# Softmax sums of the first attention: out of the value matmul instead of a matmul with ones

### What is the reference?

```python
q = q.reshape(b, HEADS, HEAD_DIM, t)      # HEADS 16, HEAD_DIM 8
k = k.reshape(b, HEADS, HEAD_DIM, s)
v = v.reshape(b, HEADS, HEAD_DIM, s)
dot = jnp.einsum('bhdt,bhds->bhts', q, k) / math.sqrt(HEAD_DIM)
mask = target_mask[:, :, :, None] * source_mask[:, :, None, :]
dot = mask * dot - (1.0 - mask) * NEG
amap = jax.nn.softmax(dot, axis=-1) * mask
out = jnp.einsum('bhts,bhds->bhdt', amap, v)
...
x = x + jnp.tanh(g_xattn[0]) * _L0_xattn_ref(_layernorm(x, axis=-1), ctx_2048, ...)
```

### What does the change do?

The ones matmuls and `oz` go. The 8 columns beside the 8 values of a head in `vz` now hold ones instead of zeros, so the sums come out of the value matmul, 8 partitions away from the values. Groups with even r write the first half of bank 6 and groups with odd r the second half, with values and sums at exchanged places. A new product with a 0/1 matrix (`swap_sums`) moves the sums to the partitions of their values, in bank 7, and the reciprocal reads them there. The gate mask is made in two forms, one for each half, and GpSimd joins the halves. Some waits on bank 7 are new.

```diff
         vsb = sb("vsb", [P, 2, P])
-        VW = 4 * (P + D0)
+        VW = 4 * P
         vz = sb("vz", [P, 2, 2, VW])
-        oz = sb("oz", [P, VW])
+        swap_z = sb("swap_z", [P, 2, P])
+        slot_of = sb("slot_of", [P, 2])
+        gate_odd = sb("gate_odd", [P, NB, F])
...
             def attn_out(b):
 
+                pool.wait_ge(S["o_read"], b + 1)
+                if b == 0:
+                    pool.wait_ge(S["gate_ready"], 2)
+                pool.tensor_tensor(y_ffn[:, 0, :], ozs[:, 0:F], gate_mask[:, b, :], ALU.mult)
+                link(pool.tensor_tensor(attn[:, :], ozs[:, F:2 * F], gate_odd[:, b, :], ALU.mult))
+                link(pool.tensor_tensor(attn[:, :], attn[:, :], y_ffn[:, 0, :], ALU.add))
                 pool.wait_ge(S["z_recip"], b + 1)
-                pool.tensor_tensor(attn[:, :], ozs[:, 0:F], recip_z[:, :], ALU.mult).then_inc(S["o_scaled"], 1)
+                pool.tensor_tensor(attn[:, :], attn[:, :], recip_z[:, :], ALU.mult).then_inc(S["o_scaled"], 1)
                 pool.wait_ge(S["o_scaled"], b + 1)
-                if b == 0:
-                    pool.wait_ge(S["gate_ready"], 1)
-                link(pool.tensor_tensor(attn[:, :], attn[:, :], gate_mask[:, b, :], ALU.mult))
                 pool.tensor_tensor(xs[:, b, :], xs[:, b, :], attn[:, :], ALU.add).then_inc(S["x0_ready"], 1)
...
             def recip_sums(b):
-                dve.wait_ge(S["o_read"], b + 1)
-                if b:
-                    dve.wait_ge(S["x0_ready"], b)
-                dve.reciprocal(recip_z[:, :], ozs[:, F:2 * F]).then_inc(S["z_recip"], 1)
+                dve.wait_ge(S["z_ps"], b + 1)
+                if b:
+                    dve.wait_ge(S["o_scaled"], b)
+                dve.reciprocal(recip_z[:, :], PS[:, 7, 0:F]).then_inc(S["z_recip"], 1)
...
-                    if k == 3 and i >= 5:
+                    if i >= 5 and k == (1 if i == LAST else RECIP_AT):
                         recip_sums(i - 5)
...
-                    if k == 8 and 5 <= i < NB + 4:
+                    if k == 12 and 5 <= i < NB + 4:
                         stats_x0(i - 5)
...
             def project_v(b):
                 pe.wait_ge(S["m_rows"], b + 1)
+                if b >= 2:
+                    pe.wait_ge(S["z_recip"], b - 1)
...
-                for what in range(2):
-                    for j in range(4):
-                        w = vz[:, b % 2, st, :] if what == 0 else oz[:, :]
-                        c0 = r * P + 32 * j
+                for j in range(4):
+                        w, what, c0 = vz[:, b % 2, st, :], r % 2, r * P + 32 * j
                         p = prob[:, (2 * r + j // 2) % 4, st * 2 * F + (j % 2) * F:st * 2 * F + (j % 2 + 1) * F]
                         mm = pe.matmul(PS[32 * j:32 * j + 32, 6, what * F:(what + 1) * F], w[:, c0:c0 + 32], p,
-                                       start=(g == 0 and what == 0), stop=(g == 7), skip_group_check=True)
+                                       start=(g == 0), stop=(g == 7), skip_group_check=True)
                 mm.then_inc(S["o_ps"], 1)
+
+            def swap_sums(b):
+
+                pe.wait_ge(S["o_read"], b + 1)
+                pe.wait_ge(S["nat_ready"], 2 * min(b + 6, NB))
+                pe.wait_ge(S["m_rows"], min(b + 3, NB))
+                pe.wait_ge(S["v_evac"], min(b + 2, NB))
+                if b == NB - 5:
+                    pe.wait_ge(S["wtotal_ready"], 1)
+                if b == 0:
+                    pe.wait_ge(S["ld_const"], 16 * 9)
+                for w in range(2):
+                    mm = pe.matmul(PS[:, 7, 0:F], swap_z[:, 1 - w, :], ozs[:, (1 - w) * F:(2 - w) * F],
+                                   start=(w == 0), stop=(w == 1))
+                mm.then_inc(S["z_ps"], 1)
 
             def turn_x(b):
                 pe.wait_ge(S["a_round"], b + 1)
                 if b == 0:
                     pe.wait_ge(S["v_evac"], NB)
+                pe.wait_ge(S["z_recip"], NB if b >= NB - 3 else NB - 1)
...
+                    if i >= 5 and u == (0 if i == LAST else Z_PLACE):
+                        swap_sums(i - 5)
                     if 3 <= i < NB + 3 and u == V_PLACE:
                         project_v(i - 3)
```

More of the change, by code:

```diff
@@ L63, in gated_cross_attention_blocks @@
                               "c_head").ap()
+    swap = np.zeros((P, 2, P), np.float32)
+    for c in range(P):
+        swap[c ^ D0, (c // D0) % 2, c] = 1.0
+    c_swap = nc.inline_tensor(swap, "c_swap").ap()
+    c_slot = nc.inline_tensor((np.arange(P)[:, None] // D0 % 2 == np.arange(2)[None]).astype(np.float32), "c_slot").ap()
     c_iota = nc.inline_tensor(np.tile(np.arange(NE, dtype=np.float32), (P, NB)), "c_iota").ap()
@@ L192, in gated_cross_attention_blocks @@
         acc = sb("acc", [P, 2, F])
-        acct = sb("acct", [P, 2, FC, P])
+        acct = nat[:, :].rearrange("p (a c t) -> p a c t", a=2, c=FC)
         yo = sb("yo", [P, 2, F])
@@ L200, in gated_cross_attention_blocks @@
             xn_ready qk_ps v_ps nat_ready hi_ready rest_ready mid_ready v_ready split_chain split_ready stored stacked_even stacked_odd vz_ready
-            s_ps s_max m_parts m_ps m_rows m_stored m_stacked t_ps prob_ready o_ps o_read z_recip o_scaled v_evac x0_ready mv1_ready rstd1
+            s_ps s_max m_parts m_ps m_rows m_stored m_stacked t_ps prob_ready o_ps o_read z_ps z_recip o_scaled v_evac x0_ready mv1_ready rstd1
             dve_chain
@@ L229, in gated_cross_attention_blocks @@
         LAST = NB + 3
-        V_PLACE, MAXIMA_PLACE = 4, 1
+        V_PLACE, MAXIMA_PLACE, Z_PLACE = 4, 1, 2
+        RECIP_AT = 6
         def pair_at(i, u, behind):
@@ L334, in _ @@
                          (g_raw[:, 0:2], bcast(g_xattn, P)), (g_raw[:, 2:4], bcast(g_ffn, P)),
-                         (causal[:, :], c_causal), (head_of[:, :], c_head), (iota_e[:, :], c_iota))
+                         (causal[:, :], c_causal), (swap_z[:, :, :], c_swap), (slot_of[:, :], c_slot), (head_of[:, :], c_head), (iota_e[:, :], c_iota))
                     load("ld_v", (wv[:, :], wv_t), (bv[:, :], bcast(bv_in, P)))
@@ L394, in spread_v @@
                     pool.wait_ge(S["ld_v"], 32)
-                    pool.wait_ge(S["ld_const"], 16 * 7)
+                    pool.wait_ge(S["ld_const"], 16 * 9)
                 pool.tensor_tensor(vsb[:, :, :], vsb[:, :, :], bv[:, :].unsqueeze(1).broadcast_to([P, 2, P]), ALU.add)\
@@ L401, in spread_v @@
                 for st in range(2):
-                    dst = vz[:, b % 2, st, :].rearrange("p (r y) -> p r y", r=4)[:, :, 0:P]\
-                        .rearrange("p r (j y) -> p r j y", j=4)[:, :, :, 0:D0]
+                    whole = vz[:, b % 2, st, :]
+                    dst = bass.AP(whole.tensor, whole.offset, [list(whole.ap[0]), [P + D0, 4], [32, 4], [1, D0]])
                     src = vsb[:, st, :].rearrange("p (j r d) -> p r j d", j=4, r=4)
@@ L580, in _ @@
                 if i == 2:
-                    act.wait_ge(S["ld_const"], 16 * 7)
+                    act.wait_ge(S["ld_const"], 16 * 9)
                     act.activation(tg[:, :], g_raw[:, :], ACT.Tanh).then_inc(S["tanh_ready"], 1)
@@ L724, in _ @@
             dve.memset(ones[:, :], 1.0)
[L725 to L728, removed]
             def norm_x(b):
@@ L812, in _ @@
                 stats_of(0, b, "ln_mv")
-            dve.memset(vz[:, :, :, :], 0.0).then_inc(S["zero_v"], 1)
+            link(dve.memset(vz[:, :, :, :], 0.0))
+            for r in range(4):
+                block = vz[:, :, :, r * P:(r + 1) * P].rearrange("p a w y -> p (a w) y")\
+                    .rearrange("p z (j y) -> p z j y", j=4)
+                last = dve.memset(block[:, :, :, D0 * (r ^ 1):D0 * (r ^ 1) + D0], 1.0)
+            last.then_inc(S["zero_v"], 1)
             for i in range(NB + 5):
@@ L834, in _ @@
                 if i == 2:
-                    dve.wait_ge(S["ld_const"], 16 * 7)
+                    dve.wait_ge(S["ld_const"], 16 * 9)
                     dve.tensor_copy(ident_b[:, :], ident[:, :]).then_inc(S["ident_ready"], 1)
@@ L841, in _ @@
                     dve.wait_ge(S["ld_gate"], 16)
-                    dve.tensor_scalar(gate_mask[:, :, :], gate_mask[:, :, :], tg[:, 0:1], None, ALU.mult)\
-                        .then_inc(S["gate_ready"], 1)
+                    dve.tensor_scalar(gate_odd[:, :, :], gate_mask[:, :, :], tg[:, 0:1], slot_of[:, 1:2],
+                                      ALU.mult, ALU.mult).then_inc(S["gate_ready"], 1)
+                    dve.wait_ge(S["gate_ready"], 1)
+                    dve.tensor_scalar(gate_mask[:, :, :], gate_mask[:, :, :], tg[:, 0:1], slot_of[:, 0:1],
+                                      ALU.mult, ALU.mult).then_inc(S["gate_ready"], 1)
             def hidden(b):
@@ L1229, in _ @@
                     up(i)
+                if i == 0:
+                    swap_sums(NB - 1)
                 if i in (2, 3, 4):
```

### What did one profiled run look like?

The page is one execution under the profiler, slowest core; times in us unless marked ns, Lnnn a source line. Parts: engine busy times, 40 slices in busy tenths (PEclk is TensorE's granted clock), DMA queues, the critical chain, the costliest instruction groups (busy, mean ns, idle before and its releaser), DMA issues.

```text
span 387.8 us, 6624 instructions
## 1 busy us (share of the span) xinstructions
PE 322.3 (83%) x2404; PEld 172.0 (44%) x2434; DVE 295.0 (76%) x608; ACT 199.5 (51%) x288; POOL 120.3 (31%) x180
## 2 busy tenths in 40 slices
PE   2257689999999998999658586989999788999994
PEld 1112254444445444444346353556556653444441
DVE  2738755777777879966999868788878478878886
ACT  7212255657586664676546427767674524323231
POOL 2872413151534223442337945233332000000000
PEclk9999689999999999999889989999999999999998
DMA  6478574759387000051000020000000000000000
GB/s 185 163 180 233 134 194 136 185 184 217 103 209 187 11 2 5 4 162 57 2 1 2 0 108 0 2 2 3 2 2 0 2 1 0 15 14 14 15 27 27
DMA packets 34728, 27.04 MB, mean 70 GB/s; under 512 B 2904, under 2 KB 34024, under 8 KB 34440
## 3 DMA queue, kind: packets, MB, share of 16 engines
q1 hardware_dynamic: 34696, 26.62, 24.6%
HBM read 19.14 MB, written 8.20 MB: 70 GB/s over the span
## 4 chain that ended last, share of the span: by engine, by line
PE 53%; DVE 20%; issue 7%; POOL 7%; DMA 6%; ACT 4%; SPq 1%; ACTq 0%; DVEq 0%; POOLq 0%
PE PS L1120 13%; PE PS L1303 12%; PE PS L1103 6%; PE PS L1075 5%; PE PS L1222 4%; DMA maxima<-mrows 3%; DVE m L902 3%; DVE qst L903 3%; DVE recip_z L758 2%; PE PS L1250 2%; PE PS L1346 2%; DMA qk_rows<-parts 2%; DVE amax L860 1%; POOL rstd L376 1%; DVE m L742 1%
## 5 line engine op out<-in xcount | busy, mean ns | idle before, releaser
L742 DVE TENSOR_REDUCE m<-PS 128x2 f32<-128x512 f32 x128 | 84.3, 687 | 34.8 <-PE PS L1075 32.8
L527 ACT ACTIVATE wide<-PS 128x1024 f32<-128x1024 f32 x64 | 65.4, 1023 | 39.1 <-PE PS L1103 38.4
L1075 PE MATMUL PS<-kst,qst 128*128 128x512 bf16 x108 | 46.6, 439 | 9.1 <-DMA kst<-qk_rows 5.1
L1103 PE MATMUL PS<-qst,kst 128*128 128x256 bf16 x256 | 39.0, 276 | 4.7 <-DMA qst<-maxima 3.6
L1120 PE MATMUL PS<-wide,vz 128*32 128x256 f32 x512 | 40.9, 391 | 2.3 <-DVE m L742 1.0
L689 ACT ACTIVATE hr<-hr 128x512 f32<-128x512 f32 x32 | 20.2, 630 | 40.1 <-DVE hr L968 40.1
L1120 PE MATMUL PS<-wide,oz 128*32 128x256 f32 x512 | 39.4, 379 | 0.0
L1222 PE MATMUL PS<-kst,nat 128*128 128x512 f32 x64 | 33.6, 607 | 0.6 <-issue 0.2
L1303 PE MATMUL PS<-w1f,xt 128*128 128x512 f32 x64 | 32.8, 594 | 0.0
L1303 PE MATMUL PS<-w2f,xt 128*128 128x512 f32 x64 | 32.7, 592 | 0.0
L1075 PEld LDWEIGHTS PS<-kst,qst 128*128 128x128 bf16 x128 | 12.4, 98 | 44.0 <-DVE m L742 33.8
(11 more groups left out here) (143 smaller groups left out, 568.6 us busy)
## 6 DMA issues: line engine op xcount, KB each, us to landing
qst<-qk_rows SPq DMA_DIRECT2D x8, 512.0 KB, 4.3
kst<-qk_rows SPq DMA_DIRECT2D x16, 256.0 KB, 5.7
qk_rows<-parts SPq DMA_DIRECT2D x8, 384.0 KB, 2.8
qk_rows<-parts SPq DMA_DIRECT2D x8, 256.0 KB, 3.1
qk_rows<-parts SPq DMA_DIRECT2D x8, 128.0 KB, 3.0
gate_mask<-in_mask_rows SPq DMA_DIRECT2D x1, 1024.0 KB, 8.7
w1f<-in_w_t SPq DMA_DIRECT2D x1, 1024.0 KB, 7.9
w2f<-in_w_t SPq DMA_DIRECT2D x1, 1024.0 KB, 9.7
```

The lines of the kernel that those rows point to most:

```text
L527: act.activation(prob[:, u % 4, :], PS[:, bank:bank + 2, :].rearrange("p a f -> p (a f)"), ACT.Exp, scale=SCALE0).then_inc(S["prob_ready"], 1)
L742: dve.tensor_reduce(m32[:, tt, :, pr], PS[:, k % 2, :].rearrange("p (e s) -> p e s", e=2), AX.X, ALU.max, negate=True).then_inc(S["s_max"], 1)
L1075: pe.matmul(PS[:, k % 2, :], qst[:, z, pr, tt * P:(tt + 1) * P], kst[:, z, pr, :, :].rearrange("p e s -> p (e s)"), start=True, stop=True)\
L1103: mm = pe.matmul(PS[:, 2 + 2 * (u % 2) + st, e * F:(e + 1) * F], kst[:, z, pr, e, st * P:(st + 1) * P], qst[:, z, pr, :], start=True, stop ...
```

### How fast was the old version?

| | value |
|---|---|
| time, median of three runs | 390.31 us |
| profiled execution, its span | 387.8 us |
| TensorE (PE) busy, share of the span | 322.3 us, 83% |
| VectorE (DVE) busy | 295.0 us, 76% |
| ScalarE (ACT) busy | 199.5 us, 51% |
| GpSimd (POOL) busy | 120.3 us, 31% |
| value matmuls `PS<-wide,vz` | 512 records, 40.9 us |
| ones matmuls `PS<-wide,oz` | 512 records, 39.4 us |

### What was predicted before the run?

TensorE was taken to set the pace in the first attention; 32 us of ones products less 7 us of swap left 25 us, of which 11 + 3 = 14 us were expected, giving 376 us, between 368 and 385 us.

### Faster or slower?

Change in run time: -1.4%.

| | before | changed |
|---|---|---|
| time, median of four runs | 389.12 us | 383.45 us |
| lowest to highest | 387.65 to 390.56 | 381.67 to 386.01 |
| profiled execution, span | 387.8 us | 381.5 us |
| TensorE busy | 322.3 us | 305.3 us |
| VectorE busy | 295.0 us | 299.2 us |

The ratio is 0.9864, with a 95% interval of 0.9814 to 0.9913. The change is faster, but by less than half of what was forecast; 383.45 us lies near the upper end of the range of 368 to 385 us.

The account below looks back on a forecast made before the run.

Parts of the forecast that it names:

- GpSimd's added operations: First attention: two more multiplies or adds a batch on GpSimd, which is busy only 7.17 of 17 us.
- 32 us of ones products: First attention, TensorE: dropping the ones half saves 0.5 us a unit, 4.0 us a batch, 32 us over 64 units.
- 7 us for the swap: TensorE: two added fp32 matmuls of 256 columns a batch, 0.86 us a batch and 7 us in all.
- 11 us that would be lost to other limits: The part of TensorE's 25 us not expected back, leaving 14 us, as VectorE's reductions, reciprocal, statistics and quantisation stop TensorE.
- TensorE sets the pace of the kernel before: First attention, 92 to 109 us: TensorE busy 16.12 of 17 us, VectorE 12.71, ScalarE 11.45.
- the same gain for six full batches: First attention: 2.1 us saved in each of six full batches, after 1 us a batch taken off for VectorE.
- The step with the weight quantisation: From 143 to 160 us VectorE is already busy 15.72 of 17 us, so almost nothing comes back.
- the fall of the clock: New waits break up TensorE, its clock drops: a quarter less speed over 100 us, about 396 us; slower by over 1%: 0.04.
- 3 us from the last two iterations: Last two iterations, without reductions: perhaps 0.3 us a unit, some lost to the quantisation of x; 3 us.
- VectorE's reductions as the next limit: A 1.48 us unit against two reductions, 1.37 us, on VectorE: TensorE stops more often, 1 us a batch taken off.

### Why was the prediction right in its direction and wrong in its size?

**What decided the outcome.** The kernel became faster because the ones products are gone: leaving them out alone, for all batches but the first, gave 15.8 us (373.43 us). It became only 5.7 us faster because what was put in their place cost 10.0 us of that again. The swap product's own work on TensorE adds up to 6.9 us (8 times 0.86 us). Leaving the swap product out of the changed kernel gave back 5.3 us (378.16 us). The other 4.7 us stand between that kernel and the removal alone; leaving out the second gate mask and GpSimd's added operations as well shortened the first attention by 2.2 us in the profile, but the median of the whole kernel by only 0.4 us (377.73 us), and the later places of the reciprocal and the statistics and the waits on bank 7, which then remain, were not taken apart further.

**Where the sum was off.** The forecast was 32 us of ones products, less 7 us for the swap, less 11 us that would be lost to other limits: 14 us. Measured, the products were 27.5 us (0.43 instead of 0.5 us a unit), as half of a group of sixteen records does not take half of its 1.00 us: eight take 0.57 us. The additions cost 10.0 us; they had been priced by TensorE's work alone. What is left of 27.5 - 10.0 - 5.7 is 11.8 us for the other limits, near the forecast 11 us in size, but in other places than those it was put down to. So the miss of 8.3 us is 4.5 us of product time that was never there, 3.0 us of additions and 0.8 us of the rest.

**Right: TensorE sets the pace of the kernel before, and its work shrinks.** The value and ones products fell from 1.00 to 0.57 us a unit, and the swap took 0.86 us a batch as priced. GpSimd's added operations are on no wait of size, but for one of 1.5 us for the values of the eighth batch.

**Wrong: the same gain for six full batches.** The forecast took 2.1 us off each of six batches and, with one of them held by the weight quantisation, came to 11 us. Measured from one batch's value projection to the next batch's, which is a step here, were 5.5 us for the four steps in the middle, 1.4 us each, and nothing for the first two together, which took 37.5 us before and after. The step with the weight quantisation, for which nothing was forecast, gained 1.5 us. Of the first two steps the first gained 1.3 us and the second lost 1.4 us. In the second the pass over the gate mask, 1.34 us on VectorE, is there twice, which the forecast did not price at all; TensorE stood still for 2.27 us behind the two passes, and a stretch at 0.68 of the clock followed. That step took 20.3 us, and 17.1 us with one mask and without the swap. The forecast had the fall of the clock as its way to lose, but for a long part of the stage and from other waits; it came for a few microseconds. Its price for that case does not come out of its terms either: a quarter less speed over 100 us costs 25 to 33 us, which on the forecast 376 us gives 401 to 409 us and not 396 us, and no run shows such a loss.

The Trainium skill, "TensorE: Matmul & The Clock Gate", section "HAM oscillation — how this bites in real kernels", says that idle gaps in TensorE's work bring its clock down and that the work behind the gap then pays for it. For this wait the trace agrees: TensorE was busy 2.12 us from 72 to 76 us, and from 76 to 80 us its clock was 0.68; with one mask it was busy 3.17 us and the clock stayed at 1.00. For another it does not: with two weight passes moved, a kernel with the same code up to there, TensorE waited 3.06 us for the maxima, busy 2.28 us from 48 to 52 us, and the clock was 1.00 there and in the 20 us behind. So a wait of this length did not bring the clock down each time, and that the wait for the masks did it is the likely reading, not a shown one.

**Wrong: 3 us from the last two iterations.** The forecast looked at TensorE's units, with no reductions between them. The stretch from the seventh value projection to the feed-forward layer went from 35.7 to 36.7 us instead. VectorE sets it: it runs one queue with the reciprocals, the quantisation of w2 and of seven batches of x, 25.9 us from the sixth reciprocal to the first feed-forward read, with 1.01 us of waits in it. The sixth reciprocal starts at 159.45 us instead of 160.72 us, 1.3 us earlier, although the copy of its sums starts 5.5 us earlier (153.87 instead of 159.38 us). In between it waits 2.83 us for the swap, which stands two units down TensorE's queue. With the removal alone there is no such wait, and the stretch took 31.7 us. Moving two of the weight passes into those 2.83 us shortened the stretch by 2.3 us in the profile; the median of the whole kernel did not show it (383.91 us).

The Trainium skill, "Perfetto Trace Analysis", section "Tensor Engine Instruction (MATMUL, LD_WEIGHTS)", calls VectorE's and ScalarE's queues strictly first in, first out. The trace agrees: the weight passes needed nothing that was missing and still stood for 2.83 us behind the reciprocal, until the program put them ahead of it.

**Half right: VectorE's reductions as the next limit.** The forecast took 1 us a batch off for them, as they would stop TensorE more often. They did: in the four middle batches TensorE waited 6.0 us for them instead of 1.7 us, 1.1 us a batch more. But that wait was not what held the time. Taking each maximum over half of the positions raised the gap between the two kernels only from 5.7 to 6.5 us, and in the four middle steps from 5.5 to 6.5 us, so it gave back 0.25 us a batch there. ScalarE took a share that was not foreseen. This is the chain of waits of the changed kernel where the magnitudes of w1 are summed between two exponentials:

```profile
103.91 0.59 ACT ozs L559
104.50 0.92 ACT hr L513
...
106.18 0.20 ACT hr L513
106.38 0.92 ACT wide L538
107.30 0.36 ACT nat L520
107.66 0.37 ACT nat L521
```

The same work (1.90 us) was there before, at 107.29 us, and the chain of waits there ran through TensorE.

**Left open.** The two stretches behind the feed-forward layer took about 97.0 or 98.5 us, and 75.0 or 77.2 to 77.9 us, from kernel to kernel, with the same instructions. In the last one it goes with the clock: the two profiles with 77.2 and 77.9 us were granted 0.93 of it there, the six with 75.0 us 0.98. For the 1.5 us of the other the clock gives no reason (0.98 in kernels of both lengths). This shifts single profiles by up to 3 us, as much as most of the parts named here, so a part smaller than that rests on its own stage of one profile. What made up the last 2 us in the first attention between the removal alone and the kernel without swap and gates was not tried. Nor was what takes the 8.3 us that the removal alone loses of its 24.1 us of TensorE work.

### What carries over to other kernels?

When work is taken off the pacing engine, price each replacement on every engine's queue and at the place where it stands. Price what is taken away from the chain too: half of the records was 0.43 of 1.00 us. A handover that costs its own work in the steady state (0.86 us on TensorE) can cost its whole queueing delay in the drain (2.83 us here), where the receiving engine stands still with all of its queue behind the wait. One-off passes (a second gate mask) count too, if they sit between the steps of a tight loop. And forecast the fill, the steady state and the drain apart: here they changed by 0, -5.5 and +1.0 us.

### What did the runs show of the hardware?

- A wait of 2.27 us, with TensorE busy 2.12 us of 4, was followed by a stretch at a granted clock of 0.68, and four fp32 records took 1.43 us in it instead of 1.13 us. With a wait of 0.83 us the clock stayed at 1.00. But a wait of 3.06 us, with TensorE busy 2.28 us of 4, left it at 1.00 as well, in a kernel with the same code up to there.
- Sixteen fp32 records in four groups of columns took 1.00 us of TensorE's chain, eight of them 0.57 us.
- A reduction from PSUM over half the elements takes 0.422 us against 0.685 us, so 256 elements fewer save 0.263 us; a straight line through the two, an estimate, leaves 0.16 us that do not depend on the size.
- The same later stages differ by 1.5 us and by 2 to 3 us between kernels that don't differ in them. The second goes with a granted clock of 0.93 instead of 0.98 in the stage.
